# An eight-image transformer block: one repeated pass per image replaced by engine programs written out in full

## The edit

The repeated pass is gone. Each of the five engine programs is now a list that names every job of every image, in an order of its own for each image. The other changes:

- All eight PSUM banks are alike. Every TensorE job names its bank in the list, and waits until that bank's last use was read. The sums h4, h5 and h6 and their transposed forms take banks like any other job, so the first matrices of h5 now write 32 rows instead of 3.
- `spare_product` is gone, and so is TensorE's wait at the start for the constants of GpSimd and VectorE.
- GpSimd's scaling of the up weights is cut into pieces, which stand between the first images' splits of queries and keys; all three splits of image 0 stand ahead of it.
- For image 0, the copies of the keys of blocks 1 and 2 go out from ScalarE's DMA queue instead of SyncE's.
- SyncE's queue begins with the text of image 0 and all late weights (`load_txt(0)`, which calls `load_weights`), then the patches of image 0 and the token weights (`load_x(0)`). Before, `load_x(0)` came first.
- At the end, much of the feed-forward of image 6 stands behind the Sinkhorn steps of image 7 or between them and its last stages.
- In some images `gelu` of chunk 0 comes ahead of the row scaling `a_rows`, with table loads on both sides.

```diff
-PE_PASS = (
-    ("E", range(0, 1), 5), ("S0", range(6, 8), 3), ("M", None, 2), ("S0", range(8, 9), 3),
-    ("QK", range(0, 1), 4), ("O", range(1, 2), 0), ("E", range(1, 2), 5), ("S2", range(0, 4), 2),
...
-class Schedule:
-
-
-    def __init__(self, B):
-        self.passes = range(-AHEAD, B + BEHIND)
-        self.job, self.tile = {}, {}
-        for it in self.passes:
-            for kind, indices, ahead in PE_PASS:
-                if not 0 <= it + ahead < B:
-                    continue
-                places, n = (self.tile, RING) if kind in SCORES else (self.job, NBANK)
-                for name in [kind] if indices is None else [f"{kind}_{i}" for i in indices]:
-                    places[name, it + ahead] = (len(places) % n, len(places) // n)
+class Banks:
+
+
+    def __init__(self):
+        self.uses = [0] * BANKS
+        self.place = {}
+
+    def take(self, job, image, bank):
+
+        before = self.uses[bank]
+        self.place[job, image] = (bank, before)
+        self.uses[bank] += 1
+        return before
...
-        score = [ctx.enter_context(nc.psum_tensor(f"score{r}", [P, 512], F32)) for r in range(RING)]
-        work = [ctx.enter_context(nc.psum_tensor(f"work{r}", [P, 512], F32)) for r in range(NBANK)]
-        sums_bank = ctx.enter_context(nc.psum_tensor("sums_bank", [P, 512], F32))
+        psum = [ctx.enter_context(nc.psum_tensor(f"bank{r}", [P, 512], F32)) for r in range(BANKS)]
...
+            def take(job, image, bank, *inputs):
+
+                before = banks.take(job, image, bank)
+                uses = dict(sorted(banks.place[name, image] for name in inputs))
+                if uses.get(bank, -1) + 1 < before:
+                    uses[bank] = before - 1
+                for other, n in uses.items():
+                    if n >= 0:
+                        pe.wait_ge(bank_free[other], n + 1)
+                return psum[bank]
+
+            def done(job, image, last):
+                last.then_inc(bank_full[banks.place[job, image][0]], 1)
...
+            def row_sum(bank, n, g):
+
+                for c in range(3):
+                    for j in range(4):
+                        h = 4 * g + j
+                        k = full_tile(c, h) if c < 2 else 9 * g + 8
+                        first = g == 0 and c == 0
+
+                        rows = 32 if first else GROUPS
+                        last = nc.tensor.matmul(bank[32 * j:32 * j + rows, 0:S],
+                                                w_b[:, c, 32 * h:32 * h + rows],
+                                                g_tile(n, k), start=first,
+                                                stop=(g == GROUPS - 1 and c == 2))
+                return last
...
+            def turn(job, image, rows, picked, r):
+
+                bank = take(job, image, r)
+                for c in range(2):
+                    nc.tensor.matmul(bank[:, H * c:H * c + H],
+                                     rows[:, P * c:P * c + P], picked[:], start=True, stop=True)
+                for j in range(4):
+                    last = nc.tensor.matmul(bank[32 * j:32 * j + 32, 2 * H:3 * H],
+                                            rows[:, 2 * P:SP], picked[:], start=True, stop=True)
+                done(job, image, last)
...
+            embed(0, 0, 0)
+            embed(0, 1, 1)
+            turn_hn(0, 0, 2)
+            turn_hn(0, 1, 3)
+            embed(1, 0, 4)
+            project(0, 0, 5)
+            embed(1, 1, 6)
+            project(0, 1, 7)
+            values(0, 2, 0)
+            values(0, 0, 1)
+            project(0, 2, 2)
+            values(0, 1, 3)
+            embed(2, 0, 4)
+            turn_hn(1, 0, 5)
+            embed(2, 1, 6)
+            scores(0, FIRST, 0, 7, 2, 1, 3, 5)
+            turn_hn(1, 1, 4)
+            scores(0, FIRST, 5, 6, 7, 2)
+            project(1, 0, 4)
+            scores(0, FIRST, 8, 1, 3, 5)
+            project(1, 1, 6)
+            scores(0, FIRST, 11, 7, 4)
+            project(1, 2, 2)
+            scores(0, FIRST, 13, 1, 3, 5, 7, 4, 1, 6, 3, 0, 5, 7, 4, 1, 6)
...
+            scores(7, PLAN, 25, 0, 3)
+            h4(7, 1)
+            ffn_up(6, 0, 5)
+            h4(7, 2)
+            t4(7, 6)
+            h5(7, 0, 4)
+            h5(7, 1)
+            h5(7, 2)
+            ffn_up(6, 1, 7)
+            t5(7, 1)
+            h6(7, 0, 0)
+            h6(7, 1)
+            h6(7, 2)
+            t6(7, 3)
+            ffn_up(6, 2, 5)
+            context(7, 0, 2)
+            context(7, 1, 6)
+            out_proj(7, 0, 4)
+            out_proj(7, 1, 1)
+            out_proj(7, 2, 7)
+            ffn_up(6, 3, 0)
+            ffn_up(6, 4, 5)
+            ffn_up(6, 5, 3)
+            ffn_down(6, 1, 2)
+            ffn_down(6, 0, 6)
+            turn_h2(7, 0, 4)
+            turn_h2(7, 1, 1)
+            ffn_down(6, 2, 7)
+            ffn_up(7, 0, 0)
+            ffn_up(7, 1, 5)
+            ffn_up(7, 2, 3)
+            ffn_up(7, 3, 6)
+            ffn_up(7, 4, 4)
+            ffn_up(7, 5, 1)
+            ffn_down(7, 1, 2)
+            ffn_down(7, 0, 7)
+            ffn_down(7, 2, 0)
...
+            def stack_block(n, b):
+
                 if n < 2:
 
                     sp.wait_ge(vector_prep, VECTOR_PREPS)
-                elif t == 0:
-
-                    wait_scores(sp, PLAN, n - 2, TILES - 1)
-                for b in ((0, 1), (2,))[t]:
-                    sp.wait_ge(parts_ready, BLOCKS * n + b + 1)
-                    for stack, parts, heads, rows in places[b]:
-
-                        first = heads.start == 0
-                        for i, part in enumerate(parts):
-                            sp.dma_start(stack[D * i:D * i + D, n % 2, heads, :],
-                                         qk_parts[rows, part, b, :])\
-                                .then_inc(stacked_first if first else stacked_rest, 16)
-
-            def one_pass(it):
-
-                spread_rows(it + 1)
-                store_logs("M", 1, it + 2, k_stack, M_ROW)
-                stack_parts(it + 4, 0)
-                load_x(it + 6)
-                load_txt(it + 6)
-                store_out(it)
-                store_logs("L", 0, it + 3, q_stack, L_ROW)
-                stack_parts(it + 4, 1)
-                store_rows(it + 2)
-
-            for it in schedule.passes:
-                one_pass(it)
+                elif b == 0:
+
+                    sp.wait_ge(*full(tile_name(PLAN, TILES - 1), n - 2))
+                for part in places[b][1:] if n == 0 and b > 0 else places[b]:
+                    stack_part(sp, n, b, *part)
+
+            load_txt(0)
+            load_x(0)
+            load_x(1)
+            load_txt(1)
+            load_x(2)
+            stack_block(0, 0)
+            stack_block(0, 1)
+            load_txt(2)
+            stack_block(1, 0)
+            stack_block(1, 1)
+            store_logs("L", 0, 0, q_stack, L_ROW)
+            load_x(3)
+            stack_block(1, 2)
+            store_logs("M", 1, 0, k_stack, M_ROW)
+            load_txt(3)
+            stack_block(2, 0)
+            stack_block(2, 1)
+            store_logs("L", 0, 1, q_stack, L_ROW)
+            store_rows(0)
+            load_txt(4)
+            load_x(4)
+            spread_rows(0)
...
-            def scale_up(half):
-
-
-                wide = HID // 2
-                coef_row = out_sb[0:HALF, :, :].rearrange("p t e -> p (t e)")[:, 0:wide]
-                for lo in range(0, HID, wide):
-                    scaled(pool.memset(coef_row, 0.0))
-                    for i, e in enumerate(EMBED_CHOICES):
-                        for j, r in enumerate(RATIO_CHOICES):
-                            rows = min(max(e - HALF * half, 0), HALF)
-                            cols = min(max(r * e - lo, 0), wide)
-                            if rows and cols:
-                                c = coef_row[0:rows, 0:cols]
-                                scaled(pool.tensor_scalar(c, c, pair[0:rows, i, j:j + 1], None,
-                                                          ALU.add))
-                    piece = w0_raw[:, half, lo:lo + wide]
-                    scaled(nc.gpsimd.tensor_tensor(piece, piece, coef_row, ALU.mult))
-
-            def scale_down():
+            wide = HID // 2
+            coef_row = out_sb[0:HALF, :, :].rearrange("p t e -> p (t e)")[:, 0:wide]
+
+            def clear_factors():
+
+                scaled(pool.memset(coef_row, 0.0))
+
+            def add_factors(half, lo, i):
+
+                e = EMBED_CHOICES[i]
+                for j, r in enumerate(RATIO_CHOICES):
+                    rows = min(max(e - HALF * half, 0), HALF)
+                    cols = min(max(r * e - lo, 0), wide)
+                    if rows and cols:
+                        c = coef_row[0:rows, 0:cols]
+                        scaled(pool.tensor_scalar(c, c, pair[0:rows, i, j:j + 1], None, ALU.add))
+
+            def scale_up(half, lo):
+
+
+                piece = w0_raw[:, half, lo:lo + wide]
```

(196 more changed lines are left out.)

2228 lines of the change are left out of this document (1559 added, 669 removed).

## The program it belongs to

```python
h = concat([cls, einsum('blk,ke->ble', patchify(x), W) + b, txt], axis=1)      # (B, 274, 192)

def attn(hn):                                   # hn = layernorm(h), 12 heads of 16
    scores = einsum('bhsd,bhtd->bhst', q, k) / sqrt(16)
    for _ in range(3):                          # Sinkhorn, in logarithms
        u = log_mu - logsumexp(scores + v[..., None, :], axis=-1)
        v = log_mu - logsumexp(scores + u[..., :, None], axis=-2)
    plan = exp(scores + u[..., :, None] + v[..., None, :]) * 274
    y = (plan @ v_heads) @ Wo + bo + hn
    return ln_g * (y - mean(y)) / sqrt(var(y) + 1e-12) + ln_b

def ffn(hn):                                    # C0, C1: sums over 3 x 3 choices of width and ratio
    return new_gelu(hn @ (w_fc * C0).T + b_fc * c0b) @ (w_proj * C1).T + b_proj * c1b

h = h + attn(layernorm(h))
h = h + ffn(layernorm(h))
```

## Where the time went without the edit

| quantity | value |
|---|---|
| median of 3 runs | 586.33 us (586.07 to 610.04) |
| profiled execution, its own time (span of its slowest core, core 7) | 586.2 us |
| spans of the eight cores | 578.8 to 586.2 us |
| mean granted TensorE clock, core 7 | 0.897 |
| TensorE busy | 498.2 us (85%), 4912 matmuls |
| ScalarE busy | 372.9 us (64%) |
| VectorE busy | 362.9 us (62%) |
| GpSimd busy | 129.5 us (22%) |

### Profiler output for the unedited kernel

One profiled execution on the slowest core, in us unless ns is written; L12 is line 12 of the kernel. 1 busy time (PEld: TensorE's weight loads), 2 busy tenths in 40 slices (PEclk: granted clock), 3 DMA queues, 4 the chain that ended last, 5 costly groups with the idle time before them and its releaser, 6 DMA issues.

```text
span 586.2 us, 13679 instructions; the slowest of 8 cores (578.8 to 586.2 us)
## 1 busy us (share of the span) xinstructions
PE 498.2 (85%) x4912; PEld 317.3 (54%) x4912; DVE 362.9 (62%) x1263; ACT 372.9 (64%) x1460; POOL 129.5 (22%) x208
## 2 busy tenths in 40 slices
PE   2448167998999999999999999998999799978966
PEld 2346123634464667566756575666565546544656
DVE  5343187645796579757984798488647853861160
ACT  1003067676677886988698769875987697864212
POOL 3258489230015001500150015001200200020020
PEclk9775655779897999999999999997999799989978
DMA  6412130113101220131013101110111000000000
GB/s 155 143 50 58 30 103 6 33 34 91 45 3 31 80 60 3 37 97 53 4 34 101 51 3 42 49 50 3 38 57 46 16 4 18 14 18 11 20 15 15
DMA packets 34141, 25.21 MB, mean 43 GB/s; under 512 B 6481, under 2 KB 32346, under 8 KB 34074
## 3 DMA queue, kind: packets, MB, share of 16 engines
q1 hardware_dynamic: 33130, 23.50, 13.8%
q10 hardware_dynamic: 944, 0.84, 0.6%
HBM read 10.57 MB, written 2.81 MB: 23 GB/s over the span
## 4 chain that ended last, share of the span: by engine, by line
PE 48%; ACT 20%; DVE 11%; DMA 6%; SPq 6%; POOL 5%; issue 4%; ACTq 0%; DVEq 0%; POOLq 0%
ACT G L1091 10%; PE score L691 8%; PE sums_bank L706 8%; PE work L856 6%; PE work L880 5%; PE sums_bank L716 5%; PE work L804 4%; ACT score L1091 4%; ACT PL L1091 4%; PE work L895 3%; POOL out_sb L566 2%; SPq L456 2%; PE work L915 2%; DMA q_stack<-log_rest 2%; DVE y_sb L1456 2%
## 5 line engine op out<-in xcount | busy, mean ns | idle before, releaser
L1091 ACT ACTIVATE score<-score,neg_r 128x274 f32<-128x274 f32 x216 | 100.3, 468 | 87.0 <-DVE neg_r L1245 85.8
L1245 DVE TENSOR_REDUCE neg_r<-score 128x1 f32<-128x274 f32 x216 | 85.9, 436 | 65.7 <-PE score L691 61.3
L1091 ACT ACTIVATE G<-score,neg_c 128x274 f32<-128x274 f32 x216 | 103.2, 497 | 24.9 <-DVE neg_c L1245 24.9
L691 PE MATMUL score<-k_stack,q_stack 96*128 96x274 bf16 (+1 forms) x384 | 93.3, 307 | 16.8 <-DMA k_stack<-qk_parts 7.4
L1245 DVE TENSOR_REDUCE neg_c<-score 128x1 f32<-128x274 f32 x216 | 83.9, 434 | 29.8 <-PE score L691 28.2
L1091 ACT ACTIVATE PL<-score 128x274 f32<-128x274 f32 x216 | 83.2, 433 | 24.4 <-PE score L691 24.3
L591 POOL TENSOR_TENSOR rstd_b<-mv_b,minus_half 128x3 f32<-128x3 f32 x8 | 7.0, 880 | 314.2 <-DVE mv_b L1400 314.2
L691 PEld LDWEIGHTS score<-k_stack,q_stack 96*128 96x128 bf16 (+1 forms) x384 | 32.8, 101 | 65.4 <-issue 16.5
L895 PE MATMUL work<-tok_w_sb,x_sb 128*128 128x192 f32 (+1 forms) x192 | 42.1, 380 | 16.4 <-DVE row_pad L1236 10.7
L1091 ACT ACTIVATION_READ_ACCUMULATOR PL<-score 128x1 f32 x216 | 52.5, 243 | 0.0
L691 PE MATMUL score<-q_stack,k_stack 99*128 99x274 bf16 x192 | 45.9, 301 | 6.1 <-DMA q_stack<-log_rest 2.8
(11 more groups left out here) (187 smaller groups left out, 916.8 us busy)
## 6 DMA issues: line engine op xcount, KB each, us to landing
x_sb<-in_x SPq DMA_DIRECT2D x7, 588.0 KB, 4.8
q_stack<-qk_parts SPq DMA_DIRECT2D x48, 72.0 KB, 2.7
k_stack<-qk_parts SPq DMA_DIRECT2D x48, 72.0 KB, 2.7
a_spread<-a_rows_dram SPq DMA_DIRECT2D x32, 68.5 KB
k_stack<-qk_parts SPq DMA_DIRECT2D x48, 36.0 KB, 2.1
q_stack<-qk_parts SPq DMA_DIRECT2D x48, 36.0 KB, 2.1
out_tokens<-out_sb SPq DMA_DIRECT2D x8, 192.0 KB
a_rows_dram<-a_row SPq DMA_DIRECT2D x8, 137.0 KB, 2.2
```

The costliest lines, as they stand in the source:

```text
L691: last = nc.tensor.matmul(score[ring][:, 0:S], still[:, h, P * c:P * c + P], move[:, h, 0:S], start=True, stop=True)
L1091: nc.scalar.activation(dst, score[ring][:, 0:S], ACT.Exp, accum_out=total[:, col:col + 1], **bias).then_inc(score_free[ring], 1)
L1245: nc.vector.tensor_reduce((neg_r, neg_c)[phase][:, col:col + 1], tile[:, 0:S], op=ALU.max, axis=AX_X, negate=True).then_inc(max_ready[phas ...
```

## Measured

New time over old: 0.9417, so faster.

| 8 cores, device us of the slowest core | before | after |
|---|---|---|
| median (range) of 4 runs each, same chip | 586.97 (586.07 to 610.04) | 552.49 (551.48 to 553.44) |
| ratio after/before, 95% interval | | 0.9417 [0.9392, 0.9443] |
| span of the slowest core in the profile | 586.2 | 551.7 |
| granted clock of the cores in the profile | 0.90 to 0.91 | 0.92 to 0.93 |

Now and then an execution of any of these kernels is a few per cent longer, with a lower granted clock on some cores (610.04 us above is one); the medians include such runs and the ratios leave them out, so a ratio can differ a little from the quotient of two medians.

What follows compares the result with a forecast made beforehand. The prediction gave start, middle and end their own limits, with TensorE bounding the middle. It summed 586.3 - 14 (start) - 13 (middle) - 4 (end) = 555 us, range 538 to 575 us.

Steps and rivals of the forecast that it cites:

- 14 at the start: Start: 21.5 us from GpSimd's earlier splits of image 0, less 7 us for late first patches; net about 14 us.
- the middle's term: Middle: 13 us gained, 10 to 12 us from dropping the spare products and 2 us from looser banks.
- TensorE is the limit: Middle: TensorE, busy 143.63 of 150 us, sets the pace, so dropping the spare products gains 10 to 12 us.
- ScalarE's room: Middle: ScalarE, busy 115.94 of 150 us, has room for four extra pairs of table loads.
- The early splits save 21.5 us at the start: Start: image 0's third split at 63.61 us waits behind weight scaling begun at 42.15 us; going first saves 21.5 us.
- Late first patches cost 5 to 9 us: Start: patches issued behind late weights put the first embedding near 19 us, what follows 5 to 9 us late.
- TensorE has 8.3 us of nothing at the end: End: TensorE idles 8.3 us after image 7's output projection; feed-forward work of image 6 there saves about 4 us.
- The feared opposite: Late patches cost 9 us or more, middle clock falls, order stalls on banks and logs: near 582 us; within 2%: 0.09.

## Review

### Why the prediction was right, and where it was wrong

The prediction said 555 us, as 586.3 less 14 at the start, 13 in the middle and 4 at the end. The kernel takes 552.49 us (ratio 0.9417 [0.9392, 0.9443]). Cut at the first and last logarithm of the softmax sums, the profiled span loses 10.0 us at the start (85.5 to 75.5), 21.3 in the middle (428.1 to 406.8) and 3.2 at the end (72.6 to 69.4). The total came within 3 us partly by luck: the start was put 4 us too high, the middle 8 us too low, and the middle's term rested on a wrong reason.

**The main cause: a new order of work that uses all eight PSUM banks freely.** The middle gives 21.3 of the 34.5 us. In it ScalarE does the same work (330.65 and 332.97 us busy) with 23.7 us less idle time. Before, its score tiles had four banks, all held for 152.6 of 428.1 us, while all eight banks of the core were held for about 3 us. After, score tiles hold more than four banks for 142 of 406.8 us, and ScalarE's waits for score tiles and their maxima fall from 81.8 to 54.7 us. The reading that fits is a stock of tiles, on which ScalarE works while TensorE does projections and feed-forward. Neither the banks nor the order gives this alone. The old orders with eight equal banks, chosen by the times of the old trace, and without the unread products, took 589.09 us against 588.64 (ratio 0.9984 [0.9953, 1.0015], middle 429.6 us). Their score tiles held more than four banks for 61.9 us, so a deeper stock helps only where the order puts it to use. That kernel was about 1% faster than the old one with only the products left out (ratio 1.0086 against before), so the banks may be worth that much by themselves. The new order with the score tiles confined to four banks and the rest to four, chosen by times as well, took 665.97 us (ratio 1.1299 [1.1256, 1.1343], middle 514.8 us), with the score matmuls waiting 38.1 us and their weight loads 61.3 us for ScalarE to give back banks in phase COLUMNS. That order was written for eight banks; one written for four might lose less, and none was run. Which of the many moves of the new order count most stays open.

**"TensorE is the limit" in the middle: wrong, and this is the step that failed.** It was read from 143.63 of 150 us busy. The test is to take TensorE's work away. With its unread products left out, the kernel before took 592.90 us against 588.25 (ratio 1.0086 [1.0056, 1.0116]), its middle 428.7 instead of 428.1 us, though the prediction counted 10 to 12 us for them. TensorE's busy time in that middle fell by only 4.8 us, though 18.8 us of matmuls were gone. Put back into the kernel after, where they are 21.8 us of recorded matmuls, they cost 4.0 us (556.48 against 552.49). So they explain none to 5 of the middle's 21.3 us; the rest belongs to the order and the banks, for which the prediction had 2 us. The term of 13 us had the right sign by luck: 10 to 12 of it came from work whose removal gains little or nothing, and the part that was worth most was put at 2. The rows that should have warned stood beside the busy share. Records of matmuls overlap; here are four of the score matmuls of the old kernel, and the same matmul's own durations (ns min/median/max), both from before (PE stands for TensorE's matmuls, PEld for its weight loads):

```profile
415.51 0.23 PEld L691 LDWEIGHTS score<-k_stack,q_stack 102*128 102x128 bf16 x3
415.51 0.79 PE L691 MATMUL score<-k_stack,q_stack 102*128 102x274 bf16 x4
416.01 0.10 PEld L691 LDWEIGHTS score<-k_stack,q_stack 102*128 102x128 bf16 x1 [0.27 <-ACT PL L1091]
...
L691 PE MATMUL score<-k_stack,q_stack x384: 277/290/451, 43.5 to 528.9; 96*128 96x274 bf16 x96, 102*128 102x274 bf16 x96
```

Four matmuls of 290 ns fill 0.79 us, and the weight load of the last one waited for ScalarE to give back a bank within them. Such a wait shows on PEld and not on PE; TensorE counts as busy meanwhile. In the whole middle of before the weight loads of score tiles waited 38.2 us for ScalarE, the matmuls themselves 3.7 us; in the kernel after the weight loads waited 17.5 us. Weight loads were busy only 92.09 of the 150 us.
The Trainium skill, page Perfetto Trace Analysis, section Identifying the Most-Contended Engine, warns that matmul busy time is no good measure of how close TensorE is to its limit, because matmuls are pipelined, and points to the rate of useful arithmetic and the busy share of the weight loads. By that rule, the trace agrees: 143.63 us for matmuls against 92.09 us for weight loads, and 428.7 against 428.1 us when the products were gone.
The same page of the Trainium skill, section Optimization Strategy, names too little PSUM for the next tile as a possible cause of gaps that repeat. This case agrees in part: the four score banks of before were all held for 152.6 us, but eight banks for the old order left its middle at 429.6 us.

**ScalarE's room** was there, as the prediction said. It makes 22 table loads of 1.28 us instead of 17, five more and not four pairs, and its waits still shrink.

**"The early splits save 21.5 us at the start": nearly so, but only with the whole new order of GpSimd.** With the patches first the kernel after has its first logarithm at 66.6 us, 18.9 us ahead of before; that is what the start would have gained without the late patches. Its embedding also starts earlier than before, at 6.85 instead of 10.69 us, as TensorE no longer waits for VectorE's constants; but in the old orders with eight banks, where it started at 8.3 us, the first logarithm stayed at 86.1. Moving only image 0's third split ahead in the kernel before brought it from 63.61 to 42.76 us but the first logarithm only from 85.5 to 78.9 us (582.67 us, ratio 0.9896 [0.9827, 0.9964]), since image 1's splits still waited behind the scaling until 66.59 us. The time between 6.6 and 18.9 us therefore belongs to the rest of the start, among it the scaling in pieces, the second queue, the order of TensorE's jobs and a higher granted clock (last part below); these weren't separated.

**"Late first patches cost 5 to 9 us": right, at the upper end; the time of the embedding was wrong.** The prediction put the first embedding near 19 us; it starts at 25.52. Patches and embedding weights go out in halves, at 14.05, 14.75, 15.22 and 15.74 us, and the last of the weights land only at 25.5 us. Issued first, they let it start at 6.85 us, the first logarithm comes at 66.6 instead of 75.5 us, and the whole kernel takes 543.46 instead of 552.49 us. The price is 9.0 us, not 7. Of the 18.7 us by which the embedding starts late, about half is made up again by the first logarithm.

**"TensorE has 8.3 us of nothing at the end, and filling it gives 4 us": the size agrees, the gap was misread.** The stretch behind the last logarithm is 3.2 us shorter. But between the last output projection and its transposes TensorE was already busy 3.88 us of 8.35, and idle for 4.48 us; now it is busy 6.61 us of 7.52, with feed-forward work of image 6. No run moved that work alone, so the link is argued from the traces.

**The feared opposite** (a lower clock in the middle and an order that stalls on banks, 582 us) didn't come: the granted clock of the middle is 0.93 where it was 0.94. But two tables of banks show what stalls would cost: the new order with its banks parted four and four took 734.51 us with the bank taken longest ago and 665.97 with the bank read first.

### What to carry to other kernels

Before a busy TensorE is called the limit, take some of its work away, or read the weight loads beside it: 21.8 us of products cost 4 us in the new kernel, and taking them away gained nothing in the old one. Count how many PSUM banks each kind of tile holds over time; a pool that is often full beside another that is not is worth opening, but only once the order of work is changed to use it, and the next bank taken should be the one that is read first. Issue what the first matmul needs before all other loads: the swap of two calls was worth 9.0 us in a kernel that had just gained 34.5.

### What was not expected of the hardware

**The clock needed little of the filler work.** The unread products look like a means to keep TensorE's clock up. In the middle the granted clock was 0.94 with them and 0.93 without them in the old kernel, and 0.93 in the new one, which has none. In the old kernel their removal even cost 0.9% (ratio 1.0086). What rose is the clock of the start: from 0 to the first logarithm it is 0.71 before and 0.86 after. A small part of that is only that TensorE starts later. These windows begin with TensorE's first matmul, before and then after; the first line of after is the time ahead of it (stretch, its us, busy us and count of PE, PEld, DVE, ACT and POOL, granted clock, DMA share, GB/s):

```profile
10.70:85.50 74.80, 41.92 (x194) 31.31 (x194) 29.63 (x90) 16.55 (x66) 42.20 (x60) 0.66 0.26 74
```

```profile
0.00:25.50 25.50, 0.00 (x0) 0.00 (x0) 7.29 (x10) 2.63 (x4) 5.54 (x36) 1.00 0.58 142
25.50:75.50 50.00, 36.40 (x190) 28.21 (x190) 27.67 (x87) 15.09 (x62) 20.47 (x37) 0.79 0.27 69
60.00:100.00 40.00, 31.02 (x146) 18.20 (x146) 31.49 (x99) 28.18 (x117) 25.43 (x31) 0.51 0.19 49
100.00:110.00 10.00, 9.06 (x64) 6.51 (x64) 5.58 (x18) 8.39 (x42) 6.73 (x8) 1.00 0.05 12
```

While TensorE has work, the start's clock is 0.66 before and 0.79 after. In the kernel after it still stands at 0.51 (about 1.2 of 2.4 GHz) from 60 to 100 us, while TensorE is busy 31.02 of 40 us, and at 1.00 in the next 10 us. What the higher clock of the start is worth in time, no run separates.

**A table of banks alone is worth over 100 us.** The old order with eight equal banks took 691.86 us with the bank taken longest ago in program order, and 589.09 us with the bank that is read first; not one instruction of work differs. The slower one also ran at a granted clock of 0.79 to 0.80 (mean of each core), the faster at 0.88 to 0.89.
